# Attention B: key projection ahead of the second score segment, then mixing and the third score segment in direct succession, masks of the third last

## The edit

In each turn the key projection of the next pair moves from behind the second score segment to ahead of it. The second score segment, the mixing and the third score segment then follow each other directly. In the third segment the score matmuls open the accumulation and the two mask matmuls close it and signal `score_ready`; before, the masks came first. ScalarE, VectorE and GpSimd run the same program in the same order.

```diff
+            def hide(a, k, start, stop):
+
+                t = TILE[k]
+                return pe.matmul(scored(a, k)[:, t * P:(t + 1) * P], w["ident_bf16"][:], w["causal"][:],
+                                 start=start, stop=stop, skip_group_check=True)
+
             def scores(n, p, unit, first):
                 i, u = PAIRS * n + p, p % 2
+                masks_last = unit == 2
                 if unit == 0:
                     pe.wait_ge(proj_stored, 3 * i + 2)
                 for a in range(2):
                     tile = 2 * unit + a
                     if not (first and tile < 3):
                         pe.wait_ge(exp_done, 8 * (i - 1) + REUSED[tile])
-                    for k in UNIT[unit]:
-                        t = TILE[k]
-                        pe.matmul(scored(a, k)[:, t * P:(t + 1) * P], w["ident_bf16"][:], w["causal"][:],
-                                  start=(k == UNIT[unit][0]), stop=False, skip_group_check=True)
+                    if not masks_last:
+                        for k in UNIT[unit]:
+                            hide(a, k, k == UNIT[unit][0], False)
                 for k in UNIT[unit]:
                     t = TILE[k]
                     for a in range(2):
                         rows = slice(a * BD, (a + 1) * BD)
                         mm = pe.matmul(scored(a, k), key[u][rows, t * P:(t + 1) * P], query[u][rows, 0:width(k)],
-                                       start=False, stop=(k == UNIT[unit][-1]), skip_group_check=True)
-                        if k == UNIT[unit][-1]:
+                                       start=masks_last, stop=(k == UNIT[unit][-1] and not masks_last), skip_group_check=True)
+                        if k == UNIT[unit][-1] and not masks_last:
                             mm.then_inc(score_ready, 1)
+                if masks_last:
+                    for a in range(2):
+                        hide(a, UNIT[unit][0], False, True).then_inc(score_ready, 1)
...
                     turn_probs(*before(n, p), 3, False)
                     turn_probs(*before(n, p), 4, False)
-                scores(n, p, 1, first)
                 if not last:
                     project(*behind(n, p), 1)
+                scores(n, p, 1, first)
                 if not first:
                     mix(*before(n, p), second)
                 scores(n, p, 2, first)
```

## The program it belongs to

```python
q = jnp.einsum('ahe,bce->bach', W_Q, x)
k = jnp.einsum('ahe,bce->bach', W_K, x)
v = jnp.einsum('ahe,bce->bach', W_V, x)
scores = jnp.einsum('bach,baCh->bacC', k, q)
causal = jnp.tril(jnp.ones((n, n), dtype=bool))
masked = jnp.where(causal, scores, jnp.float32(-MASK_VAL))
attn = jax.nn.softmax(masked / np.float32(np.sqrt(D_HEAD)), axis=-1)
z = jnp.einsum('bacC,baCh->bach', attn, v)
out = jnp.einsum('aeh,bach->bce', W_O, z)
```

## Where the time went without the edit

| | |
|---|---|
| time, median of 3 runs | 3947.73 us (3943.27 to 3950.77) |
| the profiled execution | 3938.35 us, its span 3936.5 us |
| PE busy over the whole span | 3280.5 us (83%) |
| PE busy in 2900 to 3100 us (attention B) | 98.90 of every 100 us, granted clock 1.00 |
| DVE, ACT, POOL busy in 2900 to 3000 us | 66.36, 57.20, 47.79 us |

### One profiled run, no edit

How to read it: one execution, slowest core, us unless ns; L and a number is a source line. 1 busy time by engine, 2 the same in 40 slices (tenths; PEclk the granted TensorE clock), 3 DMA queues, 4 the chain that set the end, 5 groups by cost and what they waited for, 6 DMA issues and landing times. The chain is left out here.

```text
span 3936.5 us, 55593 instructions
## 1 busy us (share of the span) xinstructions
PE 3280.5 (83%) x13628; PEld 1678.9 (43%) x13628; DVE 2775.3 (70%) x6910; ACT 2324.0 (59%) x5904; POOL 1963.7 (50%) x1884
## 2 busy tenths in 40 slices
PE   4158887888886878788888677998999999997999
PEld 2034443434343443444444343333566666662333
DVE  5688888989897988888888616434566666666433
ACT  4667767776766667777777324333555555554333
POOL 4058776867674867676767660000344444440000
PEclk9567787777787777777777788999999999999999
DMA  2100000000000000000000000000111111110000
GB/s 90 22 7 13 7 13 7 12 7 12 7 12 7 12 7 12 7 12 7 12 7 6 0 25 27 0 0 0 48 44 47 45 43 43 43 35 30 3 8 11
DMA packets 63190, 73.79 MB, mean 19 GB/s; under 512 B 10864, under 2 KB 52896, under 8 KB 62208
## 3 DMA queue, kind: packets, MB, share of 16 engines
q1 hardware_dynamic: 62976, 71.67, 6.8%
HBM read 46.47 MB, written 8.39 MB: 14 GB/s over the span
## 5 line engine op out<-in xcount | busy, mean ns | idle before, releaser
L1018 ACT ACTIVATE attend_a_sign<-attend_a_score,attend_a_guess 128x512 bf16<-128x512 f32 x1792 | 1265.2, 709 | 281.1 <-DVE attend_a_guess L1155 230.9
L1092 POOL TENSOR_SCALAR attend_a_prob<-attend_a_score,attend_a_threshold 128x512 f32<-128x512 f32 x512 | 843.3, 1647 | 0.1
L959 PE MATMUL attend_a_turned_psum<-main_ident,attend_a_prob 128*128 128x128 f32 x4096 | 758.0, 342 | 15.6 <-POOL attend_a_prob L1107 15.5
L959 PEld LDWEIGHTS attend_a_turned_psum<-main_ident,attend_a_prob 128*128 128x128 f32 x4096 | 643.1, 239 | 170.2 <-issue 127.3
L1107 POOL TENSOR_TENSOR attend_a_prob<-attend_a_prob,attend_a_score 128x512 f32<-128x512 f32 x512 | 657.8, 1285 | 77.9 <-PE attend_a_turned_psum L959 43.5
L1681 POOL TENSOR_TENSOR attention_b_prob<-attention_b_prob,attention_b_inverse 128x512 f32<-128x512 f32 (+3 forms) x512 | 355.4, 721 | 403.4 <-DVE attention_b_inverse L1614 403.4
L968 PE MATMUL attend_a_mixed_psum<-attend_a_prob_T,attend_a_padded 128*36 128x512 f32 x1024 | 542.0, 679 | 0.0
L1167 DVE SCALAR_TENSOR_TENSOR attend_a_below<-attend_a_score,attend_a_guess 128x512 f32<-128x512 f32 x512 | 457.8, 909 | 10.5 <-DVE attend_a_signs L1126 0.4
L955 PE MATMUL attend_a_turned_psum<-attend_a_max_rows,a_minus_row 48*128 48x512 bf16 x512 | 236.0, 461 | 250.5 <-ACT attend_a_prob_T L1030 248.7
L1574 ACT ACTIVATE attention_b_prob<-attention_b_score_psum,attention_b_neg_max 128x512 f32<-128x512 f32 (+3 forms) x512 | 264.2, 524 | 299.7 <-DVE attention_b_neg_max L1609 299.6
L1030 ACT ACTIVATE attend_a_prob_T<-attend_a_turned_psum 128x1024 f32<-128x1024 f32 x256 | 253.2, 1012 | 310.0 <-PE attend_a_turned_psum L959 310.0
(11 more groups left out here) (273 smaller groups left out, 4273.5 us busy)
## 6 DMA issues: line engine op xcount, KB each, us to landing
attention_b_xn<-b_xn_T SPq DMA_DIRECT2D x64, 256.0 KB, 2.3
attention_b_weights<-in_b_weights SPq DMA_DIRECT2D x64, 192.0 KB, 2.4
attend_a_query<-query_parts SPq DMA_DIRECT2D x288, 32.0 KB
attend_a_key<-key_parts SPq DMA_DIRECT2D x288, 32.0 KB
f_w_T<-in_w_T SPq DMA_DIRECT2D x4, 1280.0 KB
attention_b_weights_out<-in_b_weights SPq DMA_DIRECT2D x64, 64.0 KB, 1.8
key_parts<-project_a_key_cut SPq DMA_DIRECT2D x8, 384.0 KB, 2.5
query_parts<-project_a_query_cut SPq DMA_DIRECT2D x8, 384.0 KB, 2.5
```

What stands on the lines that cost most here:

```text
L959: mm = pe.matmul(bank[:, i, k, :], prob[j % SLOTS][:, k * P:(k + 1) * P], w["ident"][:], start=False, stop=(k == TC - 1))
L1018: act.activation(sign[(AC * k + j) % 2][:], score[r][:, j, :], ACT.Sign, bias=guess[r][:, 0, j:j + 1], scale=-1.0, accum_out=signs[:, r, k ...
L1092: pool.tensor_scalar(prob[j % SLOTS][:], score[ring][:, j, :], threshold[:, ring, j:j + 1], None, ALU.is_ge).then_inc(compared, 1)
```

## Forecast, written ahead of the run

TensorE was taken to bound attention B. A wait of 1.0 us less a saving of 0.3 us gave +0.7 us a turn, times about 62 turns +43 us, 3991 us, leaned to 3988 us; range 3964 to 4005 us.

## On the chip

Run time went up by 1.3%.

| | before | after |
|---|---|---|
| time, median of 4 executions each | 3945.5 us (3941.54 to 3950.77) | 3996.4 us (3989.81 to 3999.71) |
| profiled execution, its span | 3936.5 us | 3997.8 us |
| first to last 512-wide scores, 63 turns | 753.2 us | 811.3 us |
| a regular turn | 11.85 us | 12.59 us |

The change makes the kernel slower: ratio 1.0126, 95% interval 1.0106 to 1.0146, +50.9 us. In the two profiles the spans differ by 61.3 us, and 58.1 us of that lie between the first and the last 512-wide scores of attention B.

A forecast was written before the change was run, and what follows sets the result against it.

The forecast's parts named there:

- That TensorE limits attention B, so that its wait counts in full: Attention B: TensorE is busy 98.9% of the time, so each turn gains what it saves and loses what it newly waits.
- The size of the wait: Moved key projection, behind the eight transposes: TensorE stands still about 0.93 us for the query's store, taken as 1.0 us.
- The saving: Rearranged stretch of a turn: array layout changes fall from six to four, 0.15 us each, 0.3 us for two.
- 0.27 us of fixed time a segment: Score segments: 512 wide last 1.13 us and 256 wide 0.70 us, so 0.27 us is fixed at each.
- The sum: Whole kernel: net +0.7 us a turn, times about 62 turns, +43 us, 3991 us; forecast put at 3988 us.
- The lean downwards: Whole kernel: forecast lowered from 3991 to 3988 us, as the layout changes may give more.
- The later waits: Later in a turn: value projection on the key store and turning on GpSimd should keep a thin slack.
- The rival, 3929 us: Attention B: store lands earlier, wait mostly absorbed; 64 x 0.3 = 19 us less, 3929 us; chance of faster 0.09.

## Looking back

### Why the prediction was right

**The main cause.** The moved key projection writes the PSUM bank of the query projection and must wait until ScalarE has stored the query, behind two exponentials of the first score segment. That makes TensorE, the limiting engine, stand 0.97 us in a regular turn; the rest of the turn got 0.24 us shorter. So a regular turn takes 12.59 instead of 11.85 us, and the kernel 3996.4 instead of 3945.5 us. With only the key projection moved, the kernel took 4002.7 us against 3937.05 us. With TensorE's new order kept and the query stored ahead of the two exponentials, the wait was gone from the regular turns and the kernel took 3926.48 us, less than the kernel before beside it (3937.05). With the store between the two exponentials the turn followed one for one: the store 0.67 us earlier, the turn 0.67 us shorter. The runs isolate the cause from both sides.

**That TensorE limits attention B, so that its wait counts in full.** Right: in a regular turn 0.97 us of wait and 0.24 us of saving make +0.74 us, with nothing absorbed.

**The size of the wait.** I read 0.93 us off one turn, the end of the query's store less the start of the second segment's masks, and took 1.0 us with the wake-up and a weight load: 0.97 measured. The engine starts 0.06 us behind the store's end (3039.91 to 3039.97). The step that carried it was to notice that no instruction of the chain scores, maximum, exponentials, store is moved, so the store's distance from the first scores stays: it ended 3.83 us behind their start before the change and 3.82 us after.

**The saving.** I estimated two changes of the array's layout at 0.15 us each, 0.3 us together. Measured: 0.14 us for the masks put last alone, about 0.09 us for the key projection's move alone (0.97 of wait, 0.89 longer turn), 0.24 to 0.26 us for both. In the turns shown the 0.24 us lie in three steps: the key projection holds the engine 0.96 instead of 1.06 us, the masks 0.13 instead of 0.22, and the transposes behind them 0.44 instead of 0.49. The prediction's 0.27 us of fixed time a segment came from durations whose ends are modelled; by the starts (1.06 us for 512 wide, 0.63 for 256) it is 0.20. The mechanism behind the figure, that the engine loses time at a change between the full array and a 64-row or 64-column layout, fits these numbers, but no run varied the layouts alone. What the traces do show is when the weights are loaded (PEld). The step from key projection to mixing in the kernel before, which is such a change, and that from key projection to masks in the changed kernel, which is none:

```profile
3006.67 0.20 PEld L1508 LDWEIGHTS attention_b_mixed_psum<-attention_b_prob_T,attention_b_value 128*64 128x64 f32 x4 [0.76 <-issue]
3006.68 2.37 PE L1508 MATMUL attention_b_mixed_psum<-attention_b_prob_T,attention_b_value 128*64 128x512 f32 x16
```

```profile
3040.50 0.10 PEld L1468 LDWEIGHTS attention_b_score_psum<-b_causal,main_ident_bf 128*128 128x128 bf16 x1 [0.24 <-issue]
3040.93 0.39 PE L1468 MATMUL attention_b_score_psum<-b_causal,main_ident_bf 128*128 128x128 bf16 x4
```

In the two turns, at every change of layout (eight before, six after) the weight load starts with its matmul, at most 0.01 us ahead. Where full-array work follows full-array work and nothing is waited for, it starts 0.06 to 0.43 us ahead. That this uncovered load is the whole price of a change isn't shown.

The Trainium skill, "TensorEngine Tiling (Array Packing)", section Key Properties, says "Mode switching requires drain: Changing tiling mode (not just tile) drains the TensorE"; by that rule each change costs, and the trace agrees: 0.09 to 0.14 us for each one removed.

**The sum.** Forecast 3988 us, range 3964 to 4005; measured 3996.4. I had +43 us and then leaned down to +40; it was +50.9. For regular turns my 0.7 us was near (0.745): both of its terms, 1.0 and 0.3 us, were a little high. Left out were the special turns; these figures are of the two profiled executions, 58.1 us apart in attention B. In every eighth turn ScalarE squares for the norm ahead of the two exponentials. Such a turn was already 0.95 to 1.27 us longer than a regular one; now its wait is 2.0 to 2.4 us, and it grew by 1.02 us where a regular one grew by 0.745. In three of these seven the granted clock halved behind the wait: 6.3 us. The first turn, where there are no transposes, mixing and output of an earlier pair to fill the waits, grew by 3.9 us, about 1.7 of it again at half clock. The lean downwards, that layout changes may give more, was the weakest step: they gave less.

**The later waits.** I said that the value projection and the turning would keep their slack. Right: beside the key projection TensorE waited only 3.2 us in the 64 turns, 0.7 of it for the key's store.

**The rival, 3929 us.** That the wait would be absorbed by the store landing earlier didn't happen; it takes a change on ScalarE. Its 0.3 us a turn for what the new order gives once nothing waits was near: with the query stored ahead of the two exponentials a regular turn is 0.26 us shorter than before the change. Its 19 us was too much: that kernel is 10.6 us below the kernel before, as its first turn is 4.25 us longer.

### What to carry to other kernels

Before an instruction of the limiting engine is moved earlier, look up what frees the buffer it writes, and read from the trace how far that release is from the new place; if the release hangs on a chain that isn't moved, the difference is lost once a turn, in full. Moving the producer's own step on the other engine may turn the loss into a gain (here 1.3% above the kernel before became 0.2% below it), but only together: the same store moved in the kernel before cost 0.55 us a turn, because the exponentials it delayed freed another bank. Count special turns apart (the first, and those with extra work on another engine): a regular turn sized a 51 us loss at 43.

### What the hardware showed that I had not expected

In 8 us shortly ahead of the wait the engine was 100% busy both where the clock fell (2900 to 2908 and 3106 to 3114 us) and where it held (3004 to 3012 us, with 1.00 behind the wait). It happened in three of the seven eighth turns of the changed kernel, and in five of seven with only the key projection moved (turns of 15.6 to 15.9 us where 14.0 to 14.3 would be regular). With the idle time of the eighth turns at 1.37 to 1.69 us it happened in none of seven, nor did it in the kernel before, where it was at most 1.1. The first turn is another case: there it fell behind an idle 1.99 us in the changed kernel, 1.98 with the store ahead of both exponentials or between them, 1.74 with only the key projection moved, and 2.57 with the store moved in the kernel before. There a stretch at half clock, and mostly a shorter wait, lie a few microseconds back. With 0.79 and 0.93 us (the kernel before, and with only the masks moved) it stayed at full. Among equal waits I can't say what decides; no run isolates it.
